# Dividing the last two output tiles over all heads at once, with GpSimd adding x to one and VectorE to the other

## The chip, the cores and the metric

The kernel runs on all 8 cores of one Trainium2 chip, one batch element of the input on each core. Each core has TensorE (PE, matmul), VectorE (DVE), ScalarE (ACT), GpSimd (POOL) and SyncE (SP, which here only issues transfers). The metric is the device time of the slowest core, in microseconds: 234.09 us in the median of three runs (234.01 to 234.11).

## The reference

One layer of attention over a graph, with a layer norm before it and a residual after it. B = 8 batches, N = 1024 nodes, D = 384 features, H = 12 heads of HD = 32.

```python
h = jnp.maximum(_layernorm(x, axis=-1), 0.0)
q = _split_heads(h @ Wq + bq); k = _split_heads(h @ Wk + bk); v = _split_heads(h @ Wv + bv)
scores = jnp.einsum('bhqd,bhkd->bhqk', q, k) / jnp.sqrt(HD)
scores = scores + beta * adj[:, None]
scores = jnp.where(adj[:, None] > 0, scores, -9e15)
probs = jax.nn.softmax(scores, axis=-1)
out = jnp.einsum('bhqk,bhkd->bhqd', probs, v)      # heads joined again to 384 columns
return x + out
```

The softmax is left undivided until the end: the kernel sums the exponentials, weighs the values with the raw ones, and divides the output by the sums.

## The kernel before, in words

A core holds its 1024 nodes as 8 tiles of 128 rows. After the projections (up to about 40 us) the work is 96 units, each one head of one query tile: TensorE makes 128x1024 scores (L929), VectorE adds the mask and takes the row extreme (L747), ScalarE exponentiates and sums (L575), TensorE turns the result (L955), VectorE and ScalarE move it to SBUF (L761, L587), and TensorE weighs the values (L979). Units go in groups of 8: a pair of query tiles (PAIR = 2) times 4 heads (GH = 4), twelve groups in all. Each engine runs its own list in the order in which it is written; semaphores alone tie the engines together.

The first ten groups leave by blocks of 32x32: VectorE turns them (L777), SyncE's queue relays the inverse sums (L379), GpSimd multiplies and adds x (L452, L460), and SyncE's or GpSimd's queue stores (L325). The last two groups leave by another way, since nothing follows that could hide them:

- Group 10 (heads 4 to 7 of the last pair of tiles, columns 128 to 255): VectorE inverts the last sums (L787, `rinv`), TensorE turns the output back (L1003), VectorE divides it in one operation of 128x256 from PSUM to `o_sb` (L795, `divide`), GpSimd adds x (L466, `add_last_x`), and SyncE stores it (L398).
- Group 11 (heads 8 to 11, columns 256 to 383) has its units ordered by tile. For each tile s = 0, 1: TensorE weighs the values (L991), ScalarE copies the 128x128 result out of PSUM (L593, `move_last_o`), TensorE turns it (L998, `turn_last_output`), and `divide_last` (L807) does four operations of 128x32 on VectorE, one for each head, each of which multiplies by that head's inverse sum and adds x in place in `x_last`. SyncE waits for four of them and stores the tile (L401), then for the next four.

`x_last` is the piece of `x_res` in which x lies for these columns (128 rows, 2 tiles, 256 columns); its load signals `xl_ld`. `o_sb` is where divided outputs stand in SBUF.

The program ends with a barrier, whose records have the line L162: each engine's sequencer drains its engine, the engines meet through GpSimd's semaphore events, and the rest follow. SyncE comes to it only when all stores have landed (waits at L402 and L403). A like barrier opens the program, with the line L1086.

Of the kernel before, what the change touches and what calls it, by code (L numbers as in the profile page):

```python
# [19 lines left out]
B, N, D, H = 8, 1024, 384, 12  # L20
HD = D // H
P = 128
NT = N // P
KC = D // P
GH = P // HD
NG = H // GH
# [10 lines left out]
PAIR = 2  # L37
# [16 lines left out]
BLOCKED = GROUPS - 2  # L54
# [19 lines left out]
DMA = 16  # L74
# [42 lines left out]
def finished(q):  # L117

    n, half = divmod(q - WEIGH_FROM, 2)
    return n if half == 1 and 0 <= n < GROUPS - 1 else None  # L120
# [34 lines left out]
def gnn_layer_kernel(nc, x, adj, Wq, bq, Wk, bk, Wv, bv, beta, out):  # L155
    fp32, f32r = mybir.dt.float32, mybir.dt.float32r
    ALU, ACT = mybir.AluOpType, mybir.ActivationFunctionType
# [4 lines left out]
    with ctx:  # L162
        def sb(name, shape, where=ctx):
            return where.enter_context(nc.sbuf_tensor(name, shape, fp32))

        def bank(name, banks=1):
            return ctx.enter_context(nc.psum_tensor(name, [P, banks, CW], fp32))

        def sem(name):
            return ctx.enter_context(nc.semaphore(name))  # L170
# [16 lines left out]
        rinv, r_block = ([sb(f"{n}{i}", [P, GH, NG, PAIR]) for i in range(2)] for n in ("rinv", "r_block"))  # L187
        oT = [sb(f"oT{i}", [P, PAIR, P]) for i in range(2)]
        o_sb = sb("o_sb", [P, NG, PAIR * P])
        x_res = sb("x_res", [P, NG, PAIR * GH, HD])  # L190
        x_last = x_res[:, BLOCKED % NG:].rearrange("p s b d -> p s (b d)")
        xb = sb("xb", [P, NT, D])
        ks = sb("ks", [SK, H, N])

# [35 lines left out]
        ps_s = bank("ps_s", 2 * S_SLOTS)  # L230
# [54 lines left out]
        res_done = sem("res_done")  # L285
        last_pv_done, last_o_moved = sem("last_pv_done"), sem("last_o_moved")
        last_ot_done, last_ri_done = sem("last_ot_done"), sem("last_ri_done")
        last_res_done = sem("last_res_done")
        xr_ld, xp_ld, xl_ld = sem("xr_ld"), sem("xp_ld"), sem("xl_ld")
        out_st, out_p = sem("out_st"), sem("out_p")  # L290

        block = ctx.enter_context(nc.Block())

        def stack_q0(queue, c, j):

            for g, (_, b) in enumerate(TERMS):
                queue.dma_start(qs[HD * g:HD * (g + 1), GH * c + j, :],  # L297
                                stage(Q0, c, b)[HD * j:HD * (j + 1)]).then_inc(st_q0[c][j], DMA)

        def rows(a, pair):  # L300
            return a[PAIR * P * pair:PAIR * P * (pair + 1), :]
# [6 lines left out]
        def last_cols(a, first, count):  # L308

            cols = slice(first, first + count)  # L310
            return rows(a, PAIRS - 1).rearrange("(s p) d -> p s d", p=P)[:, :, cols]

        def load_x_res(queue, i, done):
            if i > 0:
                queue.wait_ge(out_st, DMA * GH * BATCHES[i - 1][1])
            for n in range(*BATCHES[i]):
                for j in range(GH):
                    queue.dma_start(x_res[HD * j:HD * (j + 1), n % NG], by_block(x, n, j)).then_inc(done, DMA)
# [8 lines left out]
        @block.sync  # L327
        def _(sp):
            def load_x(i):
                tiles = slice(*X_TILES[i])  # L330
                sp.dma_start(xb[:, tiles, :], x_t[:, tiles, :]).then_inc(x_ld[i], DMA)  # L331

            def load_w(i, src, ld, n):
                cols = slice(P * W_PIECES[n][0], P * W_PIECES[n][1])
                sp.dma_start(w_raw[i][:, :, cols], src.rearrange("(c p) n -> p c n", p=P)[:, :, cols]).then_inc(ld, DMA)

            for i in range(4):
                load_x(i)
            load_w(0, Wk, wk_ld[0], 0)
            load_w(1, Wq, wq_ld[0], 0)  # L340
            for i, src in enumerate((bk, bq)):
                sp.dma_start(b_rows[KC * i:KC * (i + 1), :], src.rearrange("(c p) -> c p", p=P)).then_inc(b_ld, DMA)
            load_x(4)
            load_x(5)
            load_w(0, Wk, wk_ld[1], 1)
            load_w(1, Wq, wq_ld[1], 1)
            sp.dma_start(w_raw[2][:], Wv.rearrange("(c p) n -> p c n", p=P)).then_inc(wv_ld, DMA)
            sp.dma_start(nbeta[:], beta.rearrange("(o n) -> o n", o=1).to_broadcast([P, 1])).then_inc(beta_ld, DMA)
            for t in range(DVE_MASKS):
                sp.dma_start(adj_early[t][:], adj[P * t:P * (t + 1), :]).then_inc(adj_early_ld, DMA)  # L350
            sp.dma_start(b_v[:], bv.rearrange("(o n) -> o n", o=1).to_broadcast([P, D])).then_inc(bv_ld, DMA)

            def stack_k(c, j):
                for g, (a, _) in enumerate(TERMS):
                    sp.dma_start(ks[HD * g:HD * (g + 1), GH * c + j, :],
                                 k_stage[c][HD * j:HD * (j + 1), a]).then_inc(st_k[c][j], DMA)

            for c in range(KC):
                sp.wait_ge(kq_lo, BLOCK_ORDER.index((K1, c)) + 1)
                for j in range(GH):  # L360
                    stack_k(c, j)
            sp.wait_ge(kq_lo, BLOCK_ORDER.index((Q0, KC - 1)) + 1)
            for j in range(GH):
                stack_q0(sp, KC - 1, j)

            def stack_q1(j):
                for g, (_, b) in enumerate(TERMS):
                    sp.dma_start(qs[HD * g:HD * (g + 1), j::GH, :],
                                 q_stage[HD * j:HD * (j + 1), :, b]).then_inc(st_q1[j], DMA)

            def relay_sums(i):

                here = slice(0, BATCHES[i][1] - BATCHES[i][0])
                sp.wait_ge(ri_done, i + 1)
                if i >= 2:
                    sp.wait_ge(o_scaled, BATCHES[i - 2][1])
                for j in range(GH):
                    for b in range(GH):
                        sp.dma_start(r_block[i % 2][HD * j:HD * (j + 1), b, here],  # L379
                                     rinv[i % 2][HD * b:HD * (b + 1), j, here]).then_inc(r_ld, DMA)  # L380

            load_x_res(sp, 0, xr_ld)
            relay_sums(0)
            store(sp, 0, out_st)
            for j in range(GH):
                sp.wait_ge(qk_done, PAIR_UNITS + PAIR * (H - GH + j + 1))
                if j == 0:
                    sp.wait_ge(late_lo, KC)
                stack_q1(j)
            load_x_res(sp, 1, xr_ld)  # L390
            relay_sums(1)
            store(sp, 1, out_st)
            load_x_res(sp, 2, xr_ld)
            relay_sums(2)
            store(sp, 2, out_st)
            relay_sums(PAIRS - 1)
            sp.wait_ge(x_added, 1)
            sp.dma_start(last_cols(out, D - 2 * P, P), x_last[:, :, 0:P]).then_inc(out_st, DMA)  # L398
            for s in range(PAIR):
                sp.wait_ge(last_res_done, GH * (s + 1))  # L400
                sp.dma_start(last_cols(out, D - P, P)[:, s], x_last[:, s, P:2 * P]).then_inc(out_st, DMA)  # L401
            sp.wait_ge(out_p, DMA * GH)  # L402
            sp.wait_ge(out_st, DMA * (GH * (BLOCKED - 1) + 1 + PAIR))  # L403

        @block.gpsimd
        def _(pool):
# [21 lines left out]
            cols = slice(P * (KC - 1), P * KC)  # L428
# [33 lines left out]
            def add_last_x():  # L462
                pool.wait_ge(o_divided, 1)
                pool.wait_ge(xl_ld, DMA)
                cols = x_last[:, :, 0:P]
                nc.gpsimd.tensor_tensor(cols, o_sb[:, BLOCKED % NG].rearrange("p (s n) -> p s n", s=PAIR), cols, ALU.add).then_inc(x_added, 1)  # L466
# [16 lines left out]
            for t in range(DVE_MASKS, NT):  # L483
# [17 lines left out]
                if t == NT - 1:  # L501
# [3 lines left out]
                    add_x(PAIRS - 1)  # L505
                    store(pool, PAIRS - 1, out_p)
            add_last_x()

        @block.scalar
        def _(act):  # L510
# [80 lines left out]
            def move_last_o(s):  # L591
                act.wait_ge(last_pv_done, s + 1)
                nc.scalar.copy(oT[1][:, s], ps_s[:, s, 0:P]).then_inc(last_o_moved, 1)  # L593
# [25 lines left out]
            move(UNITS - 1)  # L619
            move_last_o(0)  # L620
            move_last_o(1)

        @block.vector
        def _(dve):
# [175 lines left out]
            def divide_last(s):  # L800
                dve.wait_ge(last_ri_done, 1)
                dve.wait_ge(last_ot_done, s + 1)
                if s == 0:
                    dve.wait_ge(xl_ld, DMA)
                for j in range(GH):
                    cols = x_last[:, s, P + HD * j:P + HD * (j + 1)]
                    nc.vector.scalar_tensor_tensor(cols, ps_s[:, 2 + s, HD * j:HD * (j + 1)], rinv[0][:, j, NG - 1, s:s + 1], cols,  # L807
                                                   ALU.mult, ALU.add).then_inc(last_res_done, 1)

            def move(u):  # L810
                if u >= 0:
# [2 lines left out]
            for q in range(ROUNDS):  # L814
# [6 lines left out]
                n = finished(q)  # L821
# [11 lines left out]
            divide()  # L833
            for s in range(PAIR):
                divide_last(s)

        @block.tensor
        def _(pe):
# [259 lines left out]
```

## Time and profile before

| what | value |
|---|---|
| median of three runs | 234.09 us (234.01 to 234.11) |
| the profiled execution | 233.97 us |
| its span on the slowest core, core 0 | 232.2 us (cores: 231.0 to 232.2) |
| TensorE busy | 225.9 us, 97% |
| VectorE busy | 195.2 us, 84% |
| ScalarE busy | 186.9 us, 81% |
| GpSimd busy | 100.1 us, 43% |
| granted TensorE clock | 1.0 of full speed |

The span runs from the first to the last instruction of a core; the execution's own time is 1.77 us longer than it. Busy time is an average over the whole program and says nothing of its last microseconds, in which TensorE is done: there one reads the timeline, engine by engine, and the waits. A sequencer's own instructions (drains, semaphore events, the issue of transfers, marked with a q behind the engine, as in SPq) are not counted as busy and stand in no busy share; they are seen only when their line is asked for.

### The profile page before, as it was taken

The numbers are of one execution on the slowest core, as the hardware profiler recorded it, in microseconds if no ns is written. First come the engines' busy times: TensorE is split into PE (matmuls) and PEld (weight loads), VectorE is DVE, ScalarE is ACT, GpSimd is POOL, SyncE is SP. The second block draws the span as 40 slices with busy tenths as digits, with TensorE's granted clock in tenths as the row PEclk, the third lists the DMA queues.
The fourth block names the chain that finished last, engine by engine and source line by source line (L and its number), as shares of the span: only waits on it lengthen the run. The fifth ranks groups of instructions, "written<-read, shape, count | busy, mean of one in ns | idle before, by whom it ended". The sixth has DMA issues, their size and how long they took to land.

```text
span 232.2 us, 5577 instructions; the slowest of 8 cores (231.0 to 232.2 us)
## 1 busy us (share of the span) xinstructions
PE 225.9 (97%) x2048; PEld 182.0 (78%) x2048; DVE 195.2 (84%) x352; ACT 186.9 (81%) x342; POOL 100.1 (43%) x91
## 2 busy tenths in 40 slices
PE   7799999999999999999999999999999999999994
PEld 7687899988877787778877787777877788777883
DVE  2779983659889998999989989899898998989952
ACT  2267320469999999999999999999999999999970
POOL 2123699971279208759700294992000001505060
PEclk9999999999999999999999999999999999999999
DMA  6994499989430200020337954002230000133011
GB/s 131 270 329 151 100 249 241 220 224 220 90 50 0 93 0 3 7 89 1 97 59 162 204 99 112 3 3 42 46 52 3 0 4 2 25 46 70 5 25 45
DMA packets 32567, 20.73 MB, mean 89 GB/s; under 512 B 24662, under 2 KB 28252, under 8 KB 32540
## 3 DMA queue, kind: packets, MB, share of 16 engines
q1 hardware_dynamic: 30572, 15.13, 29.0%
q0 software_dynamic: 1968, 5.25, 8.2%
q8 instruction: 16, 0.26, 0.5%
q14 instruction: 11, 0.09, 0.1%
HBM read 9.31 MB, written 1.57 MB: 47 GB/s over the span
## 4 chain that ended last, share of the span: by engine, by line
PE 94%; DMA 3%; SPq 1%; DVE 0%; issue 0%; ACT 0%; DVEq 0%
PE ps_t L955 38%; PE ps_s L929 19%; PE ps_o L979 18%; PE ps_s L883 7%; DMA w_raw<-in_L_gnn_Wk 3%; PE ps_o L883 3%; PE ps_t L912 3%; PE ps_o L912 3%; PE ps_s L991 2%; PE ps_s L895 1%; SPq L331 1%; PE ps_t L850 1%; DVE x_res L807 0%; PE ps_o L850 0%; ACT wk L515 0%
## 5 line engine op out<-in xcount | busy, mean ns | idle before, releaser
L747 DVE CUSTOM_DVE_ANT_0 prob<-ps_s,mask 128x1024 f32<-128x1024 f32 x96 | 115.3, 1213 | 5.7 <-PE ps_s L929 5.7
L575 ACT ACTIVATE prob<-prob,nmax 128x1024 f32<-128x1024 f32 x96 | 111.1, 1166 | 10.9 <-DVE nmax L747 10.9
L955 PEld LDWEIGHTS ps_t<-ident,prob 128*128 128x128 f32 x768 | 86.6, 141 | 15.8 <-ACT prob L575 8.2
L955 PE MATMUL ps_t<-ident,prob 128*128 128x128 f32 x768 | 97.0, 274 | 0.0
L587 ACT COPY pT<-ps_t 128x512 f32<-128x512 f32 x120 | 65.4, 591 | 7.8 <-PE ps_t L955 7.8
L929 PE MATMUL ps_s<-ks,qs 96*128 96x512 f32 x192 | 62.4, 425 | 0.0
L761 DVE COPY pT<-ps_t 128x512 f32<-128x512 f32 x72 | 49.7, 690 | 13.2 <-PE ps_t L955 10.7
L979 PE MATMUL ps_o<-pT,v 128*32 128x256 f32 x704 | 42.5, 382 | 0.1
L488 POOL TENSOR_SCALAR mask<-adj_t 128x1024 f32<-128x1024 f32 x6 | 21.8, 3640 | 34.7 <-DVE nmax L747 28.1
L979 PEld LDWEIGHTS ps_o<-pT,v 128*32 128x32 f32 x704 | 20.8, 109 | 19.2 <-issue 4.4
L929 PEld LDWEIGHTS ps_s<-ks,qs 96*128 96x128 f32 x192 | 30.8, 190 | 2.3
L452 POOL TENSOR_TENSOR o_sb<-o_sb,r_block 128x256 f32<-128x256 f32 x10 | 6.1, 632 | 46.6 <-DMA r_block<-rinv 46.5
L575 ACT ACTIVATION_READ_ACCUMULATOR prob<-prob,nmax 128x1 f32 x96 | 19.9, 207 | 0.0
L489 POOL TENSOR_SCALAR adj_t<-adj_t,nbeta 128x1024 f32<-128x1024 f32 x6 | 17.1, 2849 | 0.6
L491 POOL TENSOR_TENSOR mask<-mask,adj_t 128x1024 f32<-128x1024 f32 x6 | 14.4, 2394 | 0.5
L297 POOL DMA_DIRECT2D qs<-xb x24 | 12.3, 520 | 4.3 <-DVE wq L669 4.3
L883 PE MATMUL ps_s<-hT,wk 128*128 128x512 f32 x45 | 10.7, 392 | 0.0
L883 PEld LDWEIGHTS ps_s<-hT,wk 128*128 128x128 f32 x45 | 8.4, 188 | 2.2 <-issue 0.4
L534 ACT ACTIVATE k_stage<-ps_s,b_k 128x512 fp32r<-128x512 f32 x6 | 4.1, 689 | 6.9 <-PE ps_s L883 5.5
L525 ACT ACTIVATE hT<-ps_t 128x384 fp32r<-128x384 f32 x6 | 2.7, 491 | 7.2 <-PE ps_t L850 7.2
L419 POOL TENSOR_TENSOR rstd<-veps,expo 128x2 f32<-128x2 f32 (+1 forms) x3 | 2.7, 886 | 13.0 <-DVE veps L637 13.0
L747 DVE DVE_READ_ACCUMULATOR2_ANT nmax<- 128x1 f32 x96 | 8.0, 83 | 0.0
(75 smaller groups left out, 161.6 us busy)
## 6 DMA issues: line engine op xcount, KB each, us to landing
ks<-k_stage SPq DMA_DIRECT2D x36, 128.0 KB, 4.5
adj_t<-in_adj POOLq DMA_DIRECT2D x6, 512.0 KB, 3.8
qs<-xb SPq DMA_DIRECT2D x12, 192.0 KB, 3.7
qs<-xb POOLq DMA_DIRECT2D x24, 64.0 KB, 4.0
x_res<-in_x SPq DMA_DIRECT2D x36, 32.0 KB, 2.2
out<-x_res SPq DMA_DIRECT2D x36, 32.0 KB, 1.7
mask<-in_adj SPq DMA_DIRECT2D x2, 512.0 KB, 8.7
xb<-in_x SPq DMA_DIRECT2D x4, 192.0 KB, 3.6
```

Of the source, the lines that this page charges most:

```text
L488: nc.gpsimd.tensor_scalar(m[:], adj_t[:], 0.0, MASKED, ALU.is_le, ALU.mult).then_inc(m_part, 1)
L489: nc.gpsimd.tensor_scalar(adj_t[:], adj_t[:], nbeta[:, 0:1], None, ALU.mult).then_inc(m_part, 1)
L491: nc.gpsimd.tensor_tensor(m[:], m[:], adj_t[:], ALU.add).then_inc(m_done, 1)
L575: nc.scalar.activation(p[:], p[:], ACT.Exp, bias=nmax[pair % 2][:, s, h:h + 1], scale=-1.0, accum_out=rsum[pair % 2][:, h % GH, h // GH, s ...
L587: nc.scalar.copy(pT[slot][:, TPH * half:TPH * (half + 1), s], ps_t[T_BANK[u, half]][:, 0].rearrange("p (k n) -> p k n", k=TPH)).then_inc(s ...
L747: nc.vector.tensor_tensor_reduce(out=prob[u % P_SLOTS][:], in0=ps_s[:, b:b + 2, :], in1=mask[t % (2 * PAIR)][:].rearrange("p (a n) -> p a ...
L761: nc.vector.tensor_copy(pT[slot][:, 0:TPH, s], ps_t[T_BANK[u, 0]][:, 0].rearrange("p (k n) -> p k n", k=TPH)).then_inc(first_by_dve, 1)
L883: last = nc.tensor.matmul(kq_bank(m), w[:, a, i, P * c:P * (c + 1)].bitcast(f32r), h_half(b, i, half).bitcast(f32r), start=(n == i == 0), ...
L912: last = nc.tensor.matmul(ps_v[t % 2][:, 0, 0:D], h_tile(a, t)[:, i].bitcast(f32r), wv[:, b, i].bitcast(f32r), start=(n == i == 0), stop=( ...
L929: last = nc.tensor.matmul(ps_s[:, 2 * (u % S_SLOTS) + k], qs[:, h, P * (t % TPH):P * (t % TPH + 1)].bitcast(f32r), ks[:, h, CW * k:CW * (k ...
L955: last = nc.tensor.transpose(ps_t[T_BANK[u, half]][:, 0, P * k:P * (k + 1)], prob[u % P_SLOTS][:, cols], ident[:])
L979: last = nc.tensor.matmul(weighed(n)[HD * j:HD * (j + 1), :], v[:, k, HD * h:HD * (h + 1)], pT[(GH * n + j) % T_SLOTS][:, k], start=(k == ...
```

## The change

`divide_last` now does one operation of 128x128 for each tile, which divides all four heads (the inverse sums are broadcast over 32 columns) from PSUM into `o_last`, a view of the last piece of `o_sb`. The addition of x is an operation of its own: GpSimd does it for tile 0, behind its `add_last_x`, and VectorE for tile 1 (`add_very_last_x`). SyncE stores tile 0 as before, once GpSimd has signalled; tile 1 is stored by ScalarE's queue, which issues no other transfer. SyncE's last waits take in both.

```diff
+        o_last = o_sb[:, NG - 1].rearrange("p (s n) -> p s n", s=PAIR)
...
-        last_res_done = sem("last_res_done")
+        last_divided, last_res_done = sem("last_divided"), [sem(f"last_res_done{s}") for s in range(PAIR)]
...
@@ sync
-            for s in range(PAIR):
-                sp.wait_ge(last_res_done, GH * (s + 1))
-                sp.dma_start(last_cols(out, D - P, P)[:, s], x_last[:, s, P:2 * P]).then_inc(out_st, DMA)
+            sp.wait_ge(last_res_done[0], 1)
+            sp.dma_start(last_cols(out, D - P, P)[:, 0], x_last[:, 0, P:2 * P]).then_inc(out_st, DMA)
             sp.wait_ge(out_p, DMA * GH)
-            sp.wait_ge(out_st, DMA * (GH * (BLOCKED - 1) + 1 + PAIR))
+            sp.wait_ge(out_st, DMA * (GH * (BLOCKED - 1) + 2))
+            sp.wait_ge(out_last, DMA)
@@ gpsimd
             add_last_x()
+            pool.wait_ge(last_divided, 1)
+            cols = x_last[:, 0, P:2 * P]
+            nc.gpsimd.tensor_tensor(cols, o_last[:, 0], cols, ALU.add).then_inc(last_res_done[0], 1)
@@ scalar
             move_last_o(1)
+            act.wait_ge(last_res_done[1], 1)
+            act.dma_start(last_cols(out, D - P, P)[:, 1], x_last[:, 1, P:2 * P]).then_inc(out_last, DMA)
@@ vector
             def divide_last(s):
                 dve.wait_ge(last_ri_done, 1)
                 dve.wait_ge(last_ot_done, s + 1)
-                if s == 0:
-                    dve.wait_ge(xl_ld, DMA)
-                for j in range(GH):
-                    cols = x_last[:, s, P + HD * j:P + HD * (j + 1)]
-                    nc.vector.scalar_tensor_tensor(cols, ps_s[:, 2 + s, HD * j:HD * (j + 1)], rinv[0][:, j, NG - 1, s:s + 1], cols,
-                                                   ALU.mult, ALU.add).then_inc(last_res_done, 1)
+                nc.vector.tensor_tensor(o_last[:, s].rearrange("p (h d) -> p h d", d=HD),
+                                        ps_s[:, 2 + s, 0:P].rearrange("p (h d) -> p h d", d=HD),
+                                        rinv[0][:, :, NG - 1, s].unsqueeze(2).to_broadcast([P, GH, HD]),
+                                        ALU.mult).then_inc(last_divided, 1)
+
+            def add_very_last_x():
+                dve.wait_ge(last_divided, PAIR)
+                dve.wait_ge(xl_ld, DMA)
+                cols = x_last[:, 1, P:2 * P]
+                nc.vector.tensor_tensor(cols, o_last[:, 1], cols, ALU.add).then_inc(last_res_done[1], 1)
...
             for s in range(PAIR):
                 divide_last(s)
+            add_very_last_x()
```

GpSimd's list, its last instructions, before. L325 are its stores, L466 is the addition for group 10, L162 the closing barrier.

```order
L452 TENSOR_TENSOR o_sb<-o_sb,r_block1 128x256 [waits o_done,r_ld]
L460 TENSOR_TENSOR x_res<-o_sb,x_res 128x256 [waits xp_ld,o_scaled]
L325 DMA out<-x_res 32x8x32 [waits res_done]
L325 DMA out<-x_res 32x8x32 x3
L466 TENSOR_TENSOR x_res<-o_sb,x_res 128x2x128 [waits xl_ld,o_divided]
L162 UNCONDITIONAL_BRANCH
```

The same place of GpSimd's list in the changed kernel, whose lines stand one lower here; L511 is the new addition.

```order
L453 TENSOR_TENSOR o_sb<-o_sb,r_block1 128x256 [waits o_done,r_ld]
L461 TENSOR_TENSOR x_res<-o_sb,x_res 128x256 [waits xp_ld,o_scaled]
L326 DMA out<-x_res 32x8x32 [waits res_done]
L326 DMA out<-x_res 32x8x32 x3
L467 TENSOR_TENSOR x_res<-o_sb,x_res 128x2x128 [waits xl_ld,o_divided]
L511 TENSOR_TENSOR x_res<-o_sb,x_res 128x128 [waits last_divided]
L162 UNCONDITIONAL_BRANCH
```

One addition has come between GpSimd's last work and the closing barrier, and it waits for VectorE's division of tile 0.

VectorE's list, its last instructions, before. L807 are the operations of 128x32 for group 11.

```order
L782 COPY oT0<-ps_o 128x256 [waits pv_done]
L761 COPY pT6<-ps_t1 128x4x128 [waits pv_done,t_done0]
L787 RECIPROCAL rinv0<-rsum1 128x4x4 [waits exp_done]
L795 TENSOR_TENSOR o_sb<-ps_o,rinv0 128x256 [waits res_done,ot_done,last_ri_done]
L807 SCALAR_TENSOR_TENSOR x_res<-ps_s,rinv0,x_res 128x32 [waits xl_ld,last_ot_done,last_ri_done]
L807 SCALAR_TENSOR_TENSOR x_res<-ps_s,rinv0,x_res 128x32 x3
L807 SCALAR_TENSOR_TENSOR x_res<-ps_s,rinv0,x_res 128x32 [waits last_ot_done,last_ri_done]
L807 SCALAR_TENSOR_TENSOR x_res<-ps_s,rinv0,x_res 128x32 x3
L162 UNCONDITIONAL_BRANCH
```

VectorE's list at the same place in the changed kernel; L809 is the division of a tile, L818 the addition for tile 1.

```order
L788 COPY oT0<-ps_o 128x256 [waits pv_done]
L767 COPY pT6<-ps_t1 128x4x128 [waits pv_done,t_done0]
L793 RECIPROCAL rinv0<-rsum1 128x4x4 [waits exp_done]
L801 TENSOR_TENSOR o_sb<-ps_o,rinv0 128x256 [waits res_done,ot_done,last_ri_done]
L809 TENSOR_TENSOR o_sb<-ps_s,rinv0 128x128 [waits last_ot_done,last_ri_done] x2
L818 TENSOR_TENSOR x_res<-o_sb,x_res 128x128 [waits xl_ld,last_divided]
L162 UNCONDITIONAL_BRANCH
```

Eight operations have become three, and the load of x is now waited for by the addition, not by the first division.

## Rows read from the trace of the kernel before

**Rows 1.** Spans of the cores: microseconds from first to last instruction, granted clock.

```profile
core 0: 232.2 us, clock 1.000
```

**Rows 2.** Timeline of core 0's tail: start us, us, engine, line, out<-in, count [idle before].

```profile
225.00 0.24 DVE L787 RECIPROCAL rinv<-rsum 128x16 f32<-128x16 f32 x1
225.28 0.42 DVE L795 TENSOR_TENSOR o_sb<-ps_o,rinv 128x256 f32<-128x256 f32 x1
225.78 0.73 POOL L466 TENSOR_TENSOR x_res<-o_sb,x_res 128x256 f32<-128x256 f32 x1 [1.60 <-DVE o_sb L795]
...
228.35 0.78 PE L998 MATMUL ps_s<-ident,oT 128*128 128x128 f32 x2
...
228.78 1.36 DVE L807 SCALAR_TENSOR_TENSOR x_res<-ps_s,rinv,x_res 128x32 f32<-128x32 f32 x8 [3.07 <-PE ps_s L998]
...
229.53 0.97 SPq L401 DMA_DIRECT2D out<-x_res  x2
```

**Rows 3.** Chain of waits that ended last: start us, us, what.

```profile
228.42 0.27 PE ps_s L998
```

**Rows 4.** Waits of SyncE's queue: line, for what, us in total, times, longest.

```profile
SPq L403 <- DMA out<-x_res: 1.2, 1, 1.2
```

**Rows 5.** Sequencers' records at the closing barrier: ns min/median/max, first to last start us.

```profile
L162 POOLq EVENT_SEMAPHORE  x2: 17/17/17, 232.0 to 232.1; - x2
L162 POOLq DRAIN  x1: 4050/4050/4050, 225.7 to 225.7; - x1
...
L162 DVEq DRAIN  x1: 811/811/811, 229.4 to 229.4; - x1
...
L162 SPq DRAIN  x1: 7/7/7, 231.9 to 231.9; - x1
```

**Rows 6.** The same records of GpSimd's drain on core 4, then core 7.

```profile
L162 POOLq DRAIN  x1: 4050/4050/4050, 225.1 to 225.1; - x1
...
L162 POOLq DRAIN  x1: 4047/4047/4047, 225.4 to 225.4; - x1
```

**Rows 7.** Timeline of GpSimd's last addition on core 4, then core 7.

```profile
225.17 0.73 POOL L466 TENSOR_TENSOR x_res<-o_sb,x_res 128x256 f32<-128x256 f32 x1 [0.94 <-DVE o_sb L795]
...
225.44 0.73 POOL L466 TENSOR_TENSOR x_res<-o_sb,x_res 128x256 f32<-128x256 f32 x1 [1.88 <-DVE o_sb L795]
```

**Rows 8.** VectorE's groups by shape: busy us, mean ns | idle before.

```profile
L674 DVE TENSOR_TENSOR v<-ps_o,b_v 128x384 f32<-128x384 f32 x3 | 1.7, 558 | 2.2 <-PE ps_o L912 2.2
...
L807 DVE SCALAR_TENSOR_TENSOR x_res<-ps_s,rinv,x_res 128x32 f32<-128x32 f32 x8 | 1.4, 242 | 3.1 <-PE ps_s L998 3.1
...
L663 DVE TENSOR_TENSOR wk<-w_raw,wk 128x384 fp32r<-128x384 f32 x2 | 1.1, 555 | 0.2 <-ACT wk L515 0.2
```

**Rows 9.** DMA issues: KB each, median us from issue to landing.

```profile
out<-x_res POOLq DMA_DIRECT2D x4, 32.0 KB, 1.9
...
out<-x_res SPq DMA_DIRECT2D x2, 64.0 KB, 1.6
```

**Rows 10.** Busy time by stretch; the last two columns are DMA share and GB/s.

```profile
231.00:231.25 0.25, 0.00 (x0) 0.00 (x0) 0.00 (x0) 0.00 (x0) 0.00 (x0) 1.00 0.79 240
```

**Rows 11.** GpSimd's groups by shape: busy us, mean ns | idle before.

```profile
L460 POOL TENSOR_TENSOR x_res<-o_sb,x_res 128x768 f32<-128x768 f32 x3 | 5.5, 1845 | 0.2
...
L460 POOL TENSOR_TENSOR x_res<-o_sb,x_res 128x256 f32<-128x256 f32 x1 | 0.7, 736 | 0.1
```

**Rows 12.** Timeline of GpSimd and VectorE near 19 us.

```profile
18.99 1.20 POOL L429 TENSOR_TENSOR wk<-w_raw,wk 128x384 fp32r<-128x384 f32 x1 [1.83 <-DVE xb L643]
...
18.75 0.55 DVE L669 SCALAR_TENSOR_TENSOR wq<-w_raw,wq 128x384 fp32r<-128x384 f32 x1
```

**Rows 13.** Sequencers' records at the opening barrier of the program, GpSimd's.

```profile
L1086 POOLq EVENT_SEMAPHORE  x2: 17/17/17, 0.5 to 0.6; - x2
...
L1086 POOLq DRAIN  x1: 168/168/168, 0.3 to 0.3; - x1
```

More of the change, by code:

```diff
@@ L287, in gnn_layer_kernel @@
         last_ot_done, last_ri_done = sem("last_ot_done"), sem("last_ri_done")
-        last_res_done = sem("last_res_done")
+        last_divided, last_res_done = sem("last_divided"), [sem(f"last_res_done{s}") for s in range(PAIR)]
         xr_ld, xp_ld, xl_ld = sem("xr_ld"), sem("xp_ld"), sem("xl_ld")
-        out_st, out_p = sem("out_st"), sem("out_p")
+        out_st, out_p, out_last = sem("out_st"), sem("out_p"), sem("out_last")
         block = ctx.enter_context(nc.Block())
```

## The prediction

> **What bounds the kernel now.** I first read the spans of the cores: core 0 is the slowest of eight, 232.2 us at full granted clock [rows 1], while its own execution took 233.97 us, so 1.77 us lie around the span. The page gives TensorE 97% of the span, and the chain of waits runs through TensorE until 228.7 us. Nothing before that moment is touched by the change, so the whole question is what stands between 228.7 and 232.2 us. There I read the timeline by engine, then the waits of SyncE's queue, and last the sequencers' own records on the closing barrier, which the page counts as no one's busy time.
>
> The reader is to see two strands in these 3.5 us. The first is the visible one [rows 2]: TensorE turns the two last tiles (ends 228.42 + 0.27 = 228.69 and 228.35 + 0.78 = 229.13 [rows 2, 3]), VectorE writes eight pieces of 128x32 from 228.78 to 230.14, the second store is issued as it ends, about 230.15, and SyncE waits 1.2 us more for the landing [rows 4], which puts it at 231.7. The second strand is hidden in before. Every engine drains ahead of the closing barrier, and GpSimd's drain stands at 225.7 us with 4050 ns, although its last addition ended at 225.78 + 0.73 = 226.51 [rows 2, 5]. It thus ends at 229.75, 3.24 us after the work it follows. VectorE's drain ends at 229.4 + 0.81 = 230.2, only 0.07 after its last work, and SyncE's takes 7 ns [rows 5]. SyncE's drain is at 231.9, GpSimd's first event of the barrier at 232.0 and the span ends at 232.2: GpSimd's drain has some 2.2 us of slack, and only because GpSimd does nothing after 226.51.
>
> **Is the long drain tied to the addition?** On core 4 GpSimd had sat idle 0.94 us between the issue of its stores and that addition, on core 7 1.88 us, and yet the drain starts with the addition on both and lasts 4050 and 4047 ns [rows 6, 7]; so it is not the landing of those stores that ends it. I read it as something that GpSimd does after its last operation, wherever that operation stands. What I can't exclude is an event elsewhere in the tail, since the tail runs in step on all cores.
>
> **The change on VectorE.** Eight operations of 128x32, spaced 1.36 us in all, go. Two divisions of 128x128 from PSUM and one addition of 128x128 in SBUF come. The nearest rows are the same division at 256 elements, 0.42 us [rows 2], and PSUM additions at 384, 558 ns [rows 8]: the difference is 133 ns for 128 elements, so 128 costs 425 - 133 = 0.29 us. In SBUF 384 elements take 555 ns [rows 8], and by the same slope 128 takes 0.29 us too. Bounds: 0.24 us (242 ns, the row at 32 elements [rows 8]) and 0.42 (256, no more).
> - Division of tile 0: 228.78 to 229.07, as it waits for the same transpose.
> - Division of tile 1: TensorE's second transpose ends at 229.13, and VectorE began 0.09 us after the end of the first (228.69 to 228.78); so 229.22 to 229.51.
> - The addition waits for it; 0.04 us lay between the reciprocal's end at 225.24 and the division that waits for it, at 225.28 [rows 2]. So about 229.56 to 229.85.
> VectorE ends 0.29 us earlier than 230.14.
>
> **ScalarE's store.** ScalarE's last copy is over before TensorE's second transpose starts, nothing but its own drain is queued behind this wait, and the issue starts about 0.03 us after the addition, at 229.88 instead of 230.15. No row shows a transfer issued by ScalarE. A store issued by SyncE lands 1.6 us after issue, one by GpSimd 1.9 us [rows 9]; I take 1.6, the row of the same tile, and keep 1.9. The other store, now issued near 229.64, moves 64 KB, and the burst of one such store ran at 240 GB/s [rows 10], 0.27 us; the issues are 0.24 us apart, so the collision costs between 0 and 0.27, taken 0.03. The stores' strand would land at 229.88 + 1.6 + 0.03 = 231.5, 0.2 us before the old 231.7. Bounds of that: 0.27 us earlier to 0.35 later.
>
> **GpSimd's addition.** It starts 0.08 us after the division it waits for (225.70 to 225.78 in before [rows 2]): 229.15. Its size: 768 elements take 1845 ns, 256 take 736 [rows 11], 2.17 ns for each element; 128 elements are then 736 - 277 = 0.46 us, so it ends at 229.61 and SyncE issues tile 0 at 229.64. Bounds: 0.29 us, VectorE's price, and 0.73, the row for twice the size. It overlaps VectorE's addition (229.56) by 0.05 us, and both read two operands in SBUF. The one such overlap in the trace is at the start: GpSimd's subtraction of 384 elements began at 18.99, beside VectorE's operation of 18.75 to 19.30 [rows 12], and took 1197 ns where the slope above gives 1014. So a collision costs up to 0.18 us there; here 0.05, on a strand that I expect to be the shorter one.
>
> The Trainium skill (SBUF — State Buffer, Who interferes with whom) says that a VectorE instruction with two SBUF inputs and a GpSimd one that reads SBUF exclude each other, the first holding the port to its end. By that rule VectorE's addition waits from 229.56 to 229.61, and if GpSimd took 0.73 us, until 229.88, which would eat the whole saving on the stores' strand; the row of 1197 ns agrees in direction.
>
> **The drain, and the sum.** The addition of tile 0 is now GpSimd's last operation, 3.37 us later than before (229.15 against 225.78). If the drain is 3.24 us behind the end of the last operation, it ends at 229.61 + 3.24 = 232.85. If it is 4.05 us from the issue, it ends at 229.07 + 4.05 = 233.12. I take the first, because VectorE's drain too ends by its last work. The tail behind it: at the start of the program GpSimd's drain (0.3 + 0.17 = 0.47) is followed by its event at 0.5, 0.03 us [rows 13], and from its first event at 232.0 to the end of the span 0.2 us pass [rows 5]. So the span ends at 232.85 + 0.03 + 0.2 = 233.08, against 232.2: +0.88 us. In the profiled execution that is 233.97 + 0.88 = 234.85; the median of the runs, 234.09, lies 0.12 above it, so 234.97, say 235.0 us. What was hidden by 2.2 us of slack now sticks out, and the 0.2 us saved on the stores lies beneath it. The bounds: the shortest addition (-0.17) and division (-0.05) give +0.66; the reading from the issue and the longest division (+0.13) give 1.15 + 0.13 = +1.28. That is 234.7 to 235.4.
>
> **The rivals.**
> 1. The drain is short and the stores end the kernel. The drain would be long for a reason that does not move, or that the new place removes. For it: GpSimd's drain at the start of the program takes only 168 ns behind its memsets [rows 13], and the other engines' end drains end with their work. Against it: 4050 and 4047 ns after unequal idle times [rows 6, 7]. Then the end is 0.2 us earlier: 234.09 - 0.2 = 233.9 us, no change that can be told, so not slower. It decides if the drain ends before about 231.7 (SyncE's own step to the barrier, 231.9 before, less the 0.2 saved), that is within 2.1 us of the addition's end at 229.61.
>  The Trainium skill (VectorE: DVE Perf Modes, The DRAIN you can't avoid) describes a second kind of drain, from the preamble and postamble, of about 12 ns on all five engines. By that rule this rival would hold. The SyncE row of 7 ns agrees, GpSimd's 4050 ns doesn't.
> 2. The stores get far slower by ScalarE's queue, which issues no transfer in before. To be later than GpSimd's drain the landing must come after 232.35, 2.5 us from issue against 1.6 and 1.9 in the rows. With 3.0 us: 229.88 + 3.0 + 0.5 = 233.4, +1.2 us, 235.3.
> 3. The drain is short and every term comes out low: operations at 0.24 us and no collision. VectorE ends at 229.75, 0.39 us earlier, 233.7; with a little less elsewhere it is just faster by what can be told.
>
> **How the numbers follow.** Forecast (drain exposed) 0.76, rival 1 0.17, rival 2 0.04, rival 3 0.03. About 0.2% (0.47 us) is what a measurement of this kernel can tell from no change. The forecast's own range, 234.7 to 235.4, lies beyond it; so slower is 0.76 + 0.04 less 0.02 for a drain that moves only in part: 0.78. Within: 0.17 + 0.02 = 0.19. Faster 0.03. One case of 0.76 is just short of eight in ten, so the range reaches to rival 1: 233.85 to 235.5, as the cases have both signs; the likeliest one's own is 234.7 to 235.4.
>
> **What would show it.** In the profile after: GpSimd's drain starting at about 229.1 with 3.8 to 4.05 us, its end near 232.9, and its events of the barrier directly behind it; the landing of ScalarE's store near 231.5, SyncE's last wait over well before GpSimd's drain ends, and the span 0.9 us longer on every core. VectorE's last operation ends about 229.85 and GpSimd's addition is 0.46 us. I am wrong if GpSimd's drain ends before SyncE's last wait (then the stores decide), or if ScalarE's store lands after 232.3.

## The result, and the profile after

The changed kernel takes 234.97 us (median of 7 runs, 234.21 to 235.03) against 234.09 us before (7 runs, 233.90 to 234.34); the ratio is 1.0039, 95% interval 1.0025 to 1.0054. It is slower by 0.9 us, and the interval excludes no change. Some executions of these kernels fall into a second, slower state (257 to 261 us); medians and ratios here are those of the others. In the profiled execution core 6 is the slowest, with a span of 233.1 us at a granted clock of 0.997 (before: core 0, 232.2 us [rows 1]).

The spans of different cores can't be set side by side to 0.1 us, since the cores reach the tail at different moments. I measure the tail by itself instead: from the first of the two last transposes (L998 before, L1009 after) to the end of the span of the same core. The view of this stretch gives both ends to 0.01 us, where the list of spans has only 0.1. Core 0 of the kernel before, then core 6 of the changed one (start:end, length in us, then the busy time of TensorE, its weight loads, VectorE, ScalarE and GpSimd, TensorE's clock, DMA share, GB/s):

```profile
228.35:232.16 3.81, 0.66 (x6) 0.28 (x2) 1.36 (x8) 0.27 (x1) 0.00 (x0) 1.00 0.12 34
```

```profile
228.31:233.08 4.77, 0.66 (x6) 0.28 (x2) 0.87 (x3) 0.27 (x1) 0.45 (x1) 0.83 0.09 27
```

The tail is 3.81 us before and 4.77 after: 0.96 more, and with it the whole loss. Each of the eight cores shows it: 3.81 to 3.87 us before, 4.77 on every core after.

The timeline of core 6 of the changed kernel in its tail (start us, us, engine, line):

```profile
225.74 0.73 POOL L467 TENSOR_TENSOR x_res<-o_sb,x_res 128x256 f32<-128x256 f32 x1 [1.72 <-DVE o_sb L801]
...
228.31 0.78 PE L1009 MATMUL ps_s<-ident,oT 128*128 128x128 f32 x2
...
228.75 0.29 DVE L809 TENSOR_TENSOR o_sb<-ps_s,rinv 128x128 f32<-128x128 f32 x1 [3.09 <-PE ps_s L1009]
...
229.12 0.45 POOL L511 TENSOR_TENSOR x_res<-o_sb,x_res 128x128 f32<-128x128 f32 x1 [2.64 <-DVE o_sb L809]
229.21 0.29 DVE L809 TENSOR_TENSOR o_sb<-ps_s,rinv 128x128 f32<-128x128 f32 x1 [0.16 <-PE ps_s L1009]
229.53 0.29 DVE L818 TENSOR_TENSOR x_res<-o_sb,x_res 128x128 f32<-128x128 f32 x1
229.60 0.36 SPq L401 DMA_DIRECT2D out<-x_res  x1
229.85 0.38 ACTq L627 DMA_DIRECT2D out<-x_res  x1
```

The records of the sequencers at the closing barrier, same core (line, engine, count: ns min/median/max, first to last start in us), with SyncE's last wait for a store (L404) as the last row:

```profile
L162 POOLq EVENT_SEMAPHORE  x2: 17/17/17, 232.9 to 233.0; - x2
...
L162 POOLq DRAIN  x1: 3768/3768/3768, 229.1 to 229.1; - x1
...
L162 SPq DRAIN  x1: 7/7/7, 231.7 to 231.7; - x1
...
L404 SPq EVENT_SEMAPHORE  x1: 28/28/28, 231.5 to 231.5; - x1
```

Put beside rows 5, two things changed places. In before the stores' side was last: SyncE's drain at 231.9, with GpSimd's drain over since 229.8. Now SyncE is at the barrier at 231.7, and GpSimd's drain, 3768 ns from 229.08, ends at 232.85; its events follow at 232.9. All eight cores have this drain with 3768 to 3772 ns.

The profile's own accounts don't name it. The chain of waits of the changed kernel ends with an operation of VectorE, 3.3 us before the end of the span (start us, us, what):

```profile
229.21 0.30 DVE o_sb L809
...
229.53 0.29 DVE x_res L818
```

and the waits of SyncE's queue show only a wait at the barrier that has grown from 0.2 to 1.3 us, put down to an engine that had long been done (the changed kernel, then the same wait before):

```profile
SPq L404 <- DMA out<-x_res: 1.5, 1, 1.5
SPq L162 <- PEq L162: 1.3, 1, 1.3
```

```profile
SPq L162 <- PEq L162: 0.2, 1, 0.2
```

### The profile page after: what moved, and what is told of

Same layout as the page of the kernel before. It is cut to its first block, busy times and chain, and to the rows that moved or that the text cites. A ratio compares the mean times of both kernels' runs of the same rounds, so it can differ in the third digit from the quotient of the medians.

```text
span 233.1 us, 5574 instructions; the slowest of 8 cores (231.8 to 233.1 us)
## 1 busy us (share of the span) xinstructions
PE 226.3 (97%) x2048; PEld 182.5 (78%) x2048; DVE 194.6 (83%) x347; ACT 186.8 (80%) x342; POOL 100.5 (43%) x92
## 4 chain that ended last, share of the span: by engine, by line
PE 95%; DMA 2%; DVE 1%; issue 0%; POOL 0%; SPq 0%; ACT 0%; DVEq 0%
PE ps_t L966 37%; PE ps_s L940 19%; PE ps_o L990 18%; PE ps_s L894 7%; PE ps_o L894 3%; PE ps_t L923 3%; PE ps_o L923 3%; DMA xb<-in_x 2%; PE ps_s L1002 2%; PE ps_s L906 1%; PE ps_t L861 1%; PE ps_s L854 1%; POOL rstd L420 0%; PE ps_o L861 0%; DVE stats L635 0%
## 5 line engine op out<-in xcount | busy, mean ns | idle before, releaser
L854 PE MATMUL ps_s<-ident 128*128 128x128 f32 x38 | 6.9, 360 | 1.6 <-POOL ident L411 1.6
```

## The experiments

The theory, "drain": the end is late because GpSimd's drain at the closing barrier ends some 3.2 us after its last operation, and that operation now stands 3.4 us later. Beneath it a second one, "transfers": the drain is long because it works through the transfers that GpSimd has issued. The rivals: ScalarE's queue, which the change brings in, costs the time; the drain costs a fixed time behind any computing operation; or a long drain stands only behind tensor operations.

### The closing drain left out

```diff
-        block = ctx.enter_context(nc.Block())
+        block = ctx.enter_context(nc.Block(no_gpsimd_drain=True))
```

> The changed kernel, with GpSimd's drain at the closing barrier left out and nothing else changed (SyncE still waits for every store, and for GpSimd's last addition through its store). Theory 'drain' (the end is late because GpSimd's drain ends 3.24 us after its last operation): the drain's record is gone, the stores end the kernel, the time falls from 234.97 to about 233.85 us, 0.2 below before, ratio 0.999. Rival 'ScalarE's queue' (the new queue's first transfer or its mere presence costs the 0.9 us): no change, 234.9 to 235.0, ratio 1.004.

Measured: 0.9996 of before (0.9982 to 1.0010), medians 233.63 and 233.80 us on that chip. The tail is 3.68 us on the slowest core, 3.68 to 3.77 on all eight. The repetition, beside the changed kernel on one chip:

> The changed kernel without GpSimd's closing drain once more, beside the changed kernel on the same chip. Theory 'drain': 0.9 to 1.1 us below the changed kernel, ratio to before 0.999 to 1.000. Rival 'no gain beside noise': equal to the changed kernel within 0.2 us.

> The changed kernel as it is, to have it on the chip of the three others. Theory 'drain': ratio to before 1.003 to 1.005, the drain's record 3770 ns behind the last addition. A ratio within 1.001 would say that the first comparison was chance.

Measured: 233.59 us without the drain, 0.9992 of before (0.9979 to 1.0006); the changed kernel as it is 234.64 us, 1.0039 (1.0024 to 1.0053). So 1.0 to 1.1 us lie between two kernels that differ in this one option, and the first comparison was no chance. The tails are 3.69 and 4.77 us. The barrier of the kernel without the drain, where GpSimd has no such record any more and its events follow SyncE:

```profile
L162 SPq EVENT_SEMAPHORE  x2: 17/17/17, 232.3 to 232.4; - x2
L162 POOLq EVENT_SEMAPHORE  x2: 17/17/17, 232.3 to 232.4; - x2
...
L162 SPq DRAIN  x1: 7/7/7, 232.2 to 232.2; - x1
```

ScalarE's queue as the cause falls here: it stores tile 1 in this kernel too. The option changes the barrier in one more way: each engine other than GpSimd has two events there instead of one, and from the start of SyncE's drain to the end of the span it takes 0.29 us instead of 0.22 before. Against 1.1 us that is small, and the other way.

### A late memset in the kernel before

```diff
             add_last_x()
+            pool.wait_ge(last_res_done, GH * PAIR)
+            nc.gpsimd.memset(expo[:], 0.0)
```

> The kernel before, with one memset of 128x8 on GpSimd after its last addition, which waits for VectorE's last operation (230.14 us). Nobody waits for it but the barrier. Theory 'drain': memset at about 230.2 to 230.3, drain until 230.3 + 3.24 = 233.54, span 233.54 + 0.23 = 233.8, +1.6 us, ratio 1.0066, with no part of the change in it. Rival 'only behind tensor operations' (the 168 ns at the program's start stood behind memsets): no change, ratio 1.000. Rival 'ScalarE's queue': no change, 1.000.

Measured: 1.0079 (1.0060 to 1.0099) in four executions, 235.51 against 233.80 us. The tail is 5.44 us on every core, 1.6 more than before. Timeline and barrier:

```profile
229.64 0.10 POOL L509 MEMSET expo<- 128x8 f32 x1 [3.68 <-DVE x_res L809]
```

```profile
L162 POOLq EVENT_SEMAPHORE  x2: 17/17/17, 233.0 to 233.1; - x2
...
L162 POOLq DRAIN  x1: 3383/3383/3383, 229.6 to 229.6; - x1
...
L162 SPq DRAIN  x1: 7/7/7, 231.4 to 231.4; - x1
```

An operation of 0.10 us that nobody needs costs 1.6 us by the tail (1.4 to 2.3 by the times), in a kernel that holds nothing of the change. It also kills "only behind tensor operations": behind a memset the drain is 3383 ns. In the three kernels the drain's record is longer than the last operation by 4050 - 733 = 3317, 3768 - 450 = 3318 and 3383 - 104 = 3279 ns, so it is tied to the end of the last operation, whichever that is. The record starts 0.02 to 0.04 us ahead of the operation; from the operation's end to the drain's end it is 3.28 us behind the additions and 3.26 behind the memset, on all eight cores of each kernel.

### VectorE adds x to both tiles

```diff
-            pool.wait_ge(last_divided, 1)
-            cols = x_last[:, 0, P:2 * P]
-            nc.gpsimd.tensor_tensor(cols, o_last[:, 0], cols, ALU.add).then_inc(last_res_done[0], 1)
...
-            def add_very_last_x():
-                dve.wait_ge(last_divided, PAIR)
+            def add_very_last_x(s):
+                dve.wait_ge(last_divided, s + 1)
                 dve.wait_ge(xl_ld, DMA)
-                cols = x_last[:, 1, P:2 * P]
-                nc.vector.tensor_tensor(cols, o_last[:, 1], cols, ALU.add).then_inc(last_res_done[1], 1)
+                cols = x_last[:, s, P:2 * P]
+                nc.vector.tensor_tensor(cols, o_last[:, s], cols, ALU.add).then_inc(last_res_done[s], 1)
...
             for s in range(PAIR):
                 divide_last(s)
-            add_very_last_x()
+                add_very_last_x(s)
```

> The changed kernel, but VectorE also adds x to tile 0, right behind that tile's division; GpSimd does nothing after its addition for group 10, ScalarE's queue still stores tile 1. Theory 'drain' (3.2 us behind GpSimd's last operation, 0.08 us for each transfer it has issued): the drain moves back to 3.4 us before the last operations and is hidden, 4050 ns again; VectorE ends near 229.95 on the scale on which before ends at 230.14, and the stretch from the first transpose of the last two tiles to the end of the span is about 3.7 us, against 3.85 before and 4.79 in the changed kernel. Time 0.1 to 0.2 us below before, ratio 0.999 to 1.000. Rival 'ScalarE's queue': 4.7 to 4.8 us, ratio 1.004.

Measured: 0.9998 (0.9983 to 1.0013), a tail of 3.68 us (3.66 to 3.73 on the eight cores). The drain is back to its old length and hidden:

```profile
L162 POOLq EVENT_SEMAPHORE  x2: 17/17/17, 231.7 to 231.7; - x2
L162 POOLq DRAIN  x1: 4045/4045/4045, 225.6 to 225.6; - x1
...
L162 SPq DRAIN  x1: 7/7/7, 231.6 to 231.6; - x1
```

So the one part of the change that costs is GpSimd's addition. The others together (one division for a tile, an addition behind it on VectorE, ScalarE's store) make the tail 0.1 to 0.2 us shorter, as the traces have it, and that can't be told from nothing in the times.

### What the drain works through

A second drain in the changed kernel, ahead of GpSimd's long idle time:

```diff
                     pool.dma_start(x_last, last_cols(x, D - 2 * P, 2 * P)).then_inc(xl_ld, DMA)
+                    nc.gpsimd.drain()
                     add_x(PAIRS - 1)
```

> The changed kernel with one more drain of GpSimd, put where it idles for some 7.9 us: behind the loads of x for the last pair, ahead of the wait for the last sums. Theory 'transfers' (the drain works through the transfers that GpSimd issued since its last drain, 39 in the program, 3.24 / 39 = 0.083 us each): the early drain takes about 35 x 0.083 = 2.9 us, hidden; the closing one has 4 stores left and takes about 0.3 us behind the last addition; time about 233.85 us. Rival 'fixed' (a drain behind a computing operation costs 3.24 us whatever was issued): both take 3.2 us, time 234.97 us. Rival 'ScalarE's queue': 234.97 as well, but with a short closing drain.

Measured: 0.9998 (0.9986 to 1.0009), a tail of 3.64 us (3.61 to 3.72 on the eight cores). The closing drain is short, 899 ns behind an addition of 0.45 us, although ScalarE's queue is there and the last operation is the same:

```profile
L162 POOLq DRAIN  x1: 899/899/899, 229.2 to 229.2; - x1
```

The early one was not the 2.9 us that I expected, but 5.2:

```profile
L506 POOLq DRAIN  x1: 5235/5235/5235, 210.9 to 210.9; - x1
```

It was reached while the five loads ahead of it were still being issued (until 212.17). The last of them, issued at 211.43, landed 3.2 us later, at 214.65, and the drain ended at 216.13 (core 7). The eight cores together show what ended it: its length goes from 4922 to 5287 ns, but on every one it ends 1.48 us after that landing. So this drain waited for a transfer that was still on its way. It is not the landing plus 2.9 us for the 35 transfers; where the 1.48 us come from stays open.

Then the drain by itself, in a small program of eight blocks, each with a barrier of its own (GpSimd has no work in the first and the last):

```python
def add(n):
    nc.gpsimd.tensor_tensor(y[:, n], xs[:, n, 0:256], xs[:, n, 0:256], ALU.add).then_inc(done[n], 1)
# blocks of GpSimd: add | 4 loads, add | add | 24 loads, add | 4 large loads, add | 4 loads
```

> A small program of its own, with none of the layer's arithmetic (it stores x as it came): eight blocks, each closed by a barrier with a drain, that on GpSimd hold in turn: nothing; one addition 128x256; 4 loads of 32 KB, waited for until landed, and an addition; an addition; 24 such loads, landed, and an addition; 4 loads of 512 KB, landed, and an addition; 4 loads of 32 KB, landed, no addition; nothing. Excess of the drain over the addition's end: theory 'transfers' at 0.083 us each: about 0, 0.33, 0, 2.0, 0.33 (or more, if it goes by size), 0.33. Rival 'fixed': 3.24 us in every block with an addition, once GpSimd has issued transfers. Both would be wrong if the landing before the addition makes it zero everywhere.

Measured on core 0, the drain's record of the blocks in turn (lines 42, 47, 53, 58, 64, 72):

```profile
L42 POOLq DRAIN  x1: 722/722/722, 9.5 to 9.5; - x1
...
L47 POOLq DRAIN  x1: 1064/1064/1064, 14.7 to 14.7; - x1
...
L53 POOLq DRAIN  x1: 701/701/701, 16.0 to 16.0; - x1
...
L58 POOLq DRAIN  x1: 2691/2691/2691, 31.5 to 31.5; - x1
...
L64 POOLq DRAIN  x1: 1056/1056/1056, 44.0 to 44.0; - x1
...
L72 POOLq DRAIN  x1: 371/371/371, 49.8 to 49.8; - x1
```

and two of the additions, for their length and for what GpSimd had waited for:

```profile
14.70 0.61 POOL L29 TENSOR_TENSOR y<-xs 128x256 f32<-128x256 f32 x1 [1.47 <-DMA small<-in_x]
...
31.53 0.61 POOL L29 TENSOR_TENSOR y<-xs 128x256 f32<-128x256 f32 x1 [1.49 <-DMA small<-in_x]
```

With no transfer since the last drain it is 0.1 us longer than the addition (722 and 701 ns, 711 in the mean, against 610). Four transfers add 1064 - 711 = 0.35 us, and twenty-four add 1.98: (2691 - 1064) / 20 = 81 ns for each. All of them had landed before the addition began. Size plays no part: four loads of 512 KB make a drain of 1056 ns, four of 32 KB one of 1064. Nor does the number of packets, 576 for the four large loads and 128 for the four small ones in the trace. With no operation at all (L72) four transfers make 371 ns, where a block without any has 41. The eight cores agree within 4 ns in each of these records. In the layer's kernel GpSimd issues 39 transfers (the profile after, DMA issues: KB each, us to landing):

```profile
adj_t<-in_adj POOLq DMA_DIRECT2D x6, 512.0 KB, 3.9
qs<-xb POOLq DMA_DIRECT2D x24, 64.0 KB, 4.0
...
x_res<-in_x POOLq DMA_DIRECT2D x1, 256.0 KB, 3.2
x_res<-in_x POOLq DMA_DIRECT2D x4, 32.0 KB, 2.2
out<-x_res POOLq DMA_DIRECT2D x4, 32.0 KB, 1.9
```

39 x 81 ns is 3.16 us, and with the 0.1 us of an empty drain 3.26: the measured excess of the record over the operation is 3.28 to 3.32. The closing drain of the kernel with the early one has four stores left and exceeds its addition by 899 - 450 = 0.45 us; in the small program four transfers gave 1064 - 610 = 0.45. "Fixed" is out.

### ScalarE's queue priced by itself

```diff
-            act.wait_ge(last_res_done[1], 1)
-            act.dma_start(last_cols(out, D - P, P)[:, 1], x_last[:, 1, P:2 * P]).then_inc(out_last, DMA)
...
+            sp.wait_ge(last_res_done[1], 1)
+            sp.dma_start(last_cols(out, D - P, P)[:, 1], x_last[:, 1, P:2 * P]).then_inc(out_last, DMA)
```

on the kernel without the closing drain.

> The changed kernel without GpSimd's closing drain, and with tile 1 stored by SyncE's queue behind tile 0 instead of ScalarE's. It prices ScalarE's queue by itself. SyncE is busy with tile 0 until its issue ends, about 0.1 us after VectorE's last addition, so the second issue is 0.1 us later than ScalarE's; but its landing may be faster (1.56 us from issue in before, 1.67 by ScalarE's queue). Theory 'drain': the stretch from the first transpose to the end is 3.7 us, within 0.1 of the kernel without the drain (3.72), ratio 0.999 to 1.000. Rival 'ScalarE's queue costs': 0.3 us or more shorter than 3.72.

Measured: 0.9995 (0.9977 to 1.0014). The tail is 3.90 us (3.88 to 3.91 on the eight cores), 0.2 longer than with ScalarE's store (3.68 and 3.69 us), where I had expected at most 0.1.

```profile
228.97 0.29 DVE L818 TENSOR_TENSOR x_res<-o_sb,x_res 128x128 f32<-128x128 f32 x1
229.04 0.36 SPq L401 DMA_DIRECT2D out<-x_res  x1
229.44 0.43 SPq L403 DMA_DIRECT2D out<-x_res  x1
```

VectorE's addition ends at 229.26 and SyncE can issue only at 229.44, 0.15 us later than ScalarE would (0.03 behind). The landing adds the rest: 1.7 us from issue here, 1.6 by ScalarE's queue. By the traces ScalarE's queue is a gain of some 0.2 us; the times, with intervals of 0.0013 to 0.0019 to each side, don't resolve it. Stored by SyncE the tail is no shorter than before (3.81 to 3.87 us; 3.83 here, with the barrier's extra 0.07 us taken off), though VectorE is done earlier: what this strand gained came by ScalarE's queue.

## Why the prediction was right

The forecast was 235.0 us, the measurement 234.97. An agreement to 0.03 us is luck: the interval of the ratio allows +0.6 to +1.3 us, and on another chip the two kernels took 234.64 and 233.77 us. What was right is the mechanism and its size. By its steps:

- **The drain is exposed.** As forecast: it starts at 229.1 with 3768 ns (said: 3.8 to 4.05 us from about 229.1) and ends at 232.85 (said: near 232.9), on core 6 whose tail runs 0.04 us ahead of core 0's in before. The choice between the two readings is decided: it is tied to the end of the last operation (an excess of 3317 and 3318 ns behind additions of 733 and 450 ns), not to 4.05 us from the issue. The term was read 0.04 us short: the row has the drain's start as 225.7, rounded, the trace has 225.75, so the drain ended at 229.80 and 3.28 us after its work, not 3.24.
- **The tail behind it.** Said 0.23 us to the end of the span; 233.08 - 232.85 is 0.23.
- **The sum.** Said +0.88 in the span; the tail grew by 0.96, from core 0 before to core 6 after, and by 0.90 to 0.96 whichever cores are compared, in the repetition too.
- **VectorE.** The divisions and the addition take 0.29 us each, as said; the last ends at 229.53 + 0.29 = 229.82, at the forecast's 229.85 less the 0.04 us.
- **GpSimd's addition.** 0.45 us against 0.46.
- **The stores' strand.** ScalarE's store is issued at 229.85 and SyncE's wait ends at 231.5 (said 229.88 and 231.5). The landing of the first transfer on a queue that was new to the program comes 1.6 us after its issue; rival 2 is out.
- **The two additions side by side.** They overlap from 229.53 to 229.57 on core 6. VectorE's addition is not held up: it starts 0.03 us after its division's end and takes 0.29 us, as it does beside no one in the kernel in which it adds both. The rule of the Trainium skill (SBUF — State Buffer, Who interferes with whom), that two such instructions exclude each other, would have it start or end 0.04 us later; that isn't seen here, but an overlap of 0.04 us is too short to refute it.
- **Rival 1.** It rested on the 168 ns of the opening drain [rows 13]. They fit what the small program shows: no transfer had been issued, and the drain ends 0.05 us after the last memset. The rule of the 12 ns (the Trainium skill, VectorE: DVE Perf Modes, The DRAIN you can't avoid) is near what ScalarE and VectorE show in the small program with nothing to do, 8 and 10 ns; for GpSimd it doesn't hold, with 41 ns at best and 3.28 us behind 39 transfers.

What the prediction did not know is why the drain is long. It read a constant off three cores and bet that it moves with the last operation; its reason, that VectorE's drain too ends by its last work, was an analogy. The same constant would have fitted an event elsewhere in the tail, and it said so. And one step of "what would show it" missed: the span 0.9 us longer on every core. The slowest core of one execution against the slowest of the other is 0.9 longer, but core by core the spans changed by -0.1 (core 0, 232.2 to 232.1) to +2.1 us (core 6, 231.0 to 233.1), because the cores come to their tails at other moments in each execution: core 0 had its first transpose at 227.29 against 228.35. The tail was the measure to name.

## What to carry to other kernels

At the end of a program look at the records of the barrier, not only at the chain of waits: GpSimd's drain costs here 0.08 us for each transfer that it has issued since its last drain, and it ends only that long behind GpSimd's last operation, so a small late operation on GpSimd can cost far more than itself. Give late work to another engine, put a drain of GpSimd where it idles, or, where every result is waited for in another way, leave the closing one out; what else that drain may guard was not tested. Issuing GpSimd's transfers from another queue should do as well by the 81 ns for each, but no version here tried it. None of the versions tried here (0.9992 to 0.9998) can be told from the kernel before: what they win is the 0.9 us that the late operation lost.

## What the runs showed of the hardware that I had not expected

- GpSimd's drain grows with the number of transfers issued, 81 ns each (4 against 24), and not with their size or packets (1056 and 1064 ns for four of 512 KB and of 32 KB), and it does so though all have landed.
- A drain that follows close on transfers waits for them: behind five loads it lasted 4922 to 5287 ns and ended 1.48 us after the last landing on every core.
- A store by a queue that the program had not used before is no slower: 1.6 us to landing by ScalarE's queue, 1.5 to 1.7 by SyncE's.
